# Bias as product rows, row scale in the gelu, and the residual split between VectorE and POOL in an int8 feed-forward

**Trace summary.** The page is one execution under the profiler, slowest core; times in us unless marked ns, Lnnn a source line. Parts: engine busy times, 40 slices in busy tenths (PEclk is TensorE's granted clock), DMA queues, the critical chain, the costliest instruction groups (busy, mean ns, idle before and its releaser), DMA issues. The chain is left out here.

```text
span 7785.2 us, 175567 instructions
## 1 busy us (share of the span) xinstructions
PE 6061.6 (78%) x58872; PEld 3909.2 (50%) x58872; DVE 4178.9 (54%) x7888; ACT 3570.7 (46%) x9034; POOL 2375.7 (31%) x3452
## 2 busy tenths in 40 slices
PE   4788878887887989999999772247783237699999
PEld 3555545553334667777777541124452114344454
DVE  4388867776884124343433557667566767511111
ACT  0266634444553124443444339976327986411111
POOL 0277645554552000000000445521345531111110
PEclk9899989996556999999999995569995559899999
DMA  4400011110002531111111123322233322200000
GB/s 137 149 0 0 0 43 44 44 44 17 0 0 75 193 108 37 36 37 40 36 37 37 77 90 112 110 75 72 92 132 108 112 88 71 68 10 9 9 9 12
DMA packets 354139, 461.53 MB, mean 59 GB/s; under 512 B 120064, under 2 KB 229696, under 8 KB 353760
## 3 DMA queue, kind: packets, MB, share of 16 engines
q1 hardware_dynamic: 330464, 433.68, 18.2%
q10 hardware_dynamic: 23552, 26.23, 0.9%
HBM read 264.71 MB, written 195.05 MB: 59 GB/s over the span
## 5 line engine op out<-in xcount | busy, mean ns | idle before, releaser
L2068 ACT ACTIVATE junk<-ps,bias,const 128x128 bf16<-128x128 f32 x2048 | 959.3, 1332 | 6.2 <-DVE bias L2022 6.2
L2068 ACT ACTIVATION_READ_ACCUMULATOR junk<-ps,bias,const 128x1 f32 x2048 | 937.2, 1078 | 0.0
L2097 PE MATMUL ps<-kT,qT 32*128 32x128 bf16 x2048 | 157.7, 302 | 673.7 <-ACT qT L2081 440.1
L2004 POOL TENSOR_SCALAR nat<-nat,const 128x288 f32<-128x288 f32 x384 | 544.6, 1427 | 408.0 <-DMA nat<-qkv_dram 392.7
L2332 PE MATMUL ps<-actT,wu 128*128 128x512 f32 x1152 | 515.9, 600 | 3.4 <-ACT actT L2314 3.4
L2305 ACT ACTIVATE gel<-ps,bu 128x512 f32<-128x512 f32 x144 | 92.0, 684 | 808.1 <-PE ps L2339 808.1
L2097 PEld LDWEIGHTS ps<-kT,qT 32*128 32x128 bf16 x2048 | 88.5, 124 | 742.8 <-ACT junk L2068 700.3
L2618 POOL COPY row<-x 128x288 f32 (+1 forms) x128 | 54.8, 429 | 1295.2 <-PE ps L2730 1294.8
L2019 DVE TENSOR_REDUCE negm<-ps 128x8 f32<-128x1024 f32 x256 | 313.5, 1225 | 253.8 <-PE ps L2097 253.8
L348 POOL TENSOR_TENSOR row<-row,gain 128x288 f32<-128x288 f32 x320 | 254.2, 794 | 527.4 <-DVE row L343 527.4
L2671 ACT ACTIVATE P<-ps 128x2048 f32<-128x2048 f32 x128 | 240.4, 1878 | 352.3 <-PE ps L2714 352.3
(11 more groups left out here) (286 smaller groups left out, 15752.7 us busy)
## 6 DMA issues: line engine op xcount, KB each, us to landing
qkv_dram<-nat SPq DMA_DIRECT2D x128, 432.0 KB, 2.4
nat<-qkv_dram SPq DMA_DIRECT2D x128, 432.0 KB, 3.3
q_dram<-hd SPq DMA_DIRECT2D x128, 384.0 KB, 2.4
v_dram<-vs SPq DMA_DIRECT2D x64, 512.0 KB, 3.6
hd<-q_dram SPq DMA_DIRECT2D x128, 256.0 KB, 2.6
hv<-v_dram SPq DMA_DIRECT2D x128, 136.0 KB
v_dram<-vs ACTq DMA_DIRECT2D x32, 512.0 KB, 3.2
hd<-v_dram SPq DMA_DIRECT2D x64, 256.0 KB, 2.7
```

The source lines that it names most:

```text
L2004: last = g.tensor_scalar(r, r, const[:, 3 + m:4 + m], const[:, 8 + m:9 + m], ALU.mult, ALU.max)
L2068: last = act.activation(junk[:, n, :], ps[:, 2 * h + b_, 128 * c:128 * c + 128], ACT.Exp, bias=bias[:, u, n:n + 1], scale=const[:, 6:7], a ...
L2097: last = pe.matmul(ps[:, j, 128 * c:128 * c + 128], qT[r, u, c, :], kT[r, u, c, :], start=True, stop=True, skip_group_check=True)
```

**Timings so far.**

| what | value |
|---|---|
| measured time, median of 3 runs | 7784.55 us (7783.2 to 7786.44) |
| the profiled execution, its own time | 7787.0 us |
| span of the profiled execution | 7785.2 us |
| busy in the whole span: PE / DVE / ACT / POOL | 78% / 54% / 46% / 31% |
| first and last gelu of the feed-forward start at | 1829.5 us and 2428.3 us |
| mean of one DVE scale step L1700, 128x1152 | 1351 ns |
| mean of one DVE bias step L1703, 128x1152 | 1419 ns |
| mean of the DVE steps L1709 and L1711, 128x288 | 451 and 610 ns |
| mean of one gelu L1744, 128x1152 | 1164 ns |

**Computes.**

```python
def quant_act(x):
    s = max(abs(x), axis=-1) / 127.0 + 1e-08
    q = clip(round(x / s), -127.0, 127.0)
    return (q, s, sum(q, axis=-1))

def quant_linear(q, s, qsum, w, b):
    sw = (max(w, 1) - min(w, 1)) / 255.0 + 1e-08
    zw = round(-min(w, 1) / sw) - 128.0
    qw = clip(round(w / sw[:, None]) + zw[:, None], -128.0, 127.0)
    acc = einsum('bnk,ok->bno', q, qw) - qsum * zw
    return acc * (s * sw) + b

h = layer_norm(x, ln3_g, ln3_b, 1e-05)      # rows of 288
q8, s, sm = quant_act(h)
h = quant_linear(q8, s, sm, wfc1, bfc1)     # 288 -> 1152
h = gelu(h, approximate=False)
q8, s, sm = quant_act(h)
x = x + quant_linear(q8, s, sm, wfc2, bfc2) # 1152 -> 288
```

**Modification.** The division of work is redone in three places. The bias of the first layer, divided by the weight scale, is cut into three bf16 parts, stored to DRAM and loaded into six further rows of the first layer's weights; POOL writes the reciprocal of the row scale, in bf16 parts, into six further columns of the rounded row. The VectorE step that multiplied by the row scale and added the bias is taken out, and the gelu gets the row scale as its `scale`, from a copy `s2` that POOL makes. VectorE's two steps on the second layer's product become one, and POOL adds the bias and that product to x in two steps.

```diff
--- before.py
+++ after.py
@@ -1629,10 +1629,16 @@
             with ExitStack() as st:
                 s = norming(st, True)
                 a = rounding(st, "na", C)
+                a.int8 = sb(st, "na_int12", [128, 2, CA + NCOR], BF16)
+                K = FF // 128
+                sw9 = sb(st, "sw9", [128, K])
+                b9 = sb(st, "b9", [128, K])
+                b9p = sb(st, "b9p", [128, 3, K], BF16)
+                s2 = sb(st, "s2", [128, 2])
+                rest = sb(st, "rest", [128, 1])
                 b = rounding(st, "ha", FF)
                 actT = sb(st, "actT", [128, 2, NC, 128], BF16)
                 swu = sb(st, "swu", [128, FF])
-                bu = sb(st, "bu", [128, FF])
                 swd = sb(st, "swd", [128, C])
                 bd = sb(st, "bd", [128, C])
                 raw = sb(st, "raw", [128, FF])
@@ -1644,13 +1650,20 @@
                     def _(sp):
                         loads(sp, [(s.gain[:], t["L0_xattn_ln3_g"].partition_broadcast(128)),
                                    (s.shift[:], t["L0_xattn_ln3_b"].partition_broadcast(128)),
-                                   (bu[:], t["L0_xattn_bfc1"].partition_broadcast(128)),
+                                   (sw9[:], sw_dram[6 * C:6 * C + FF].rearrange("(p k) -> p k", k=K)),
+                                   (b9[:], t["L0_xattn_bfc1"].rearrange("(p k) -> p k", k=K)),
                                    (bd[:], t["L0_xattn_bfc2"].partition_broadcast(128)),
                                    (swu[:], sw_dram[6 * C:6 * C + FF].partition_broadcast(128)),
                                    (swd[:], sw_dram[ROWS:ROWS + C].partition_broadcast(128))])
+                        sp.wait_ge(b_parts, 1)
+                        sp.dma_start(bsw_dram.rearrange("m (p k) -> p m k", k=K), b9p[:], allow_slow_non_contiguous=True).then_inc(b_stored, 16)
+                        sp.wait_ge(b_stored, 16)
+                        loads(sp, [(w8[CA - 256 + r:CA - 256 + r + 1, 2, 6 * C:6 * C + FF], bsw_dram[m:m + 1])
+                                   for r, m in enumerate((0, 1, 2, 0, 1, 0))])
                         sp.wait_ge(loaded, load_n[0])
 
-                    ready_loads = load_n[0]
+                    rows_loads = load_n[0]
+                    ready_loads = load_n[0] - 16 * NCOR
 
                     @block.gpsimd
                     def _(g):
@@ -1670,10 +1683,30 @@
                             if N:
                                 norm_pool_b(g, i + 3, w, s)
                             if T_:
+                                hold(g)
+                                g.tensor_tensor(xb(i - 1), xb(i - 1), bd[:], ALU.add).then_inc(x_bias.up(), 1)
+                                g.wait_ge(*x_bias.after(i - 1))
+                                hold(g)
                                 g.wait_ge(*y_res.after(i - 1))
-                                g.tensor_tensor(xb(i - 1), y[:], bd[:], ALU.add).then_inc(x_new.up(), 1)
+                                hold(g)
+                                g.tensor_tensor(xb(i - 1), xb(i - 1), y[:], ALU.add).then_inc(x_new.up(), 1)
                             if N:
-                                round_pool(g, i + 3, w, a, C, n_int, n_hi, n_cor)
+                                j = i + 3
+                                round_pool(g, j, w, a, C, n_int, n_hi, n_cor)
+                                if later(j, 2):
+                                    g.wait_ge(*ff_gelu.after(j - 2))
+                                    hold(g)
+                                g.tensor_copy(s2[:, w:w + 1], a.s[:, w:w + 1])
+                                one = a.rs[:, w:w + 1]
+                                g.tensor_copy(a.int8[:, w, CA:CA + 3], one.broadcast_to((128, 3))).then_inc(rs_1.up(), 1)
+                                g.wait_ge(*rs_1.after(j))
+                                g.tensor_tensor(rest[:], one, a.int8[:, w, CA:CA + 1], ALU.subtract).then_inc(rs_2.up(), 1)
+                                g.wait_ge(*rs_2.after(j))
+                                hold(g)
+                                g.tensor_copy(a.int8[:, w, CA + 3:CA + 5], rest[:].broadcast_to((128, 2))).then_inc(rs_3.up(), 1)
+                                g.wait_ge(*rs_3.after(j))
+                                g.tensor_tensor(a.int8[:, w, CA + 5:CA + 6], rest[:], a.int8[:, w, CA + 3:CA + 4],
+                                                ALU.subtract).then_inc(rs_parts.up(), 1)
                         sweep(g, body)
 
                     init = step_n[0]
@@ -1682,6 +1715,12 @@
                     def _(v):
                         v.wait_ge(loaded, ready_loads)
                         v.wait_ge(step, init)
+                        link(v, v.reciprocal(sw9[:], sw9[:]))
+                        link(v, v.tensor_tensor(b9[:], b9[:], sw9[:], ALU.mult))
+                        for m in range(2):
+                            link(v, v.tensor_copy(b9p[:, m], b9[:]))
+                            link(v, v.tensor_tensor(b9[:], b9[:], b9p[:, m], ALU.subtract))
+                        v.tensor_copy(b9p[:, 2], b9[:]).then_inc(b_parts, 1)
 
                         def body(i, u, N, F, S, A, T_):
                             k, w = i + 1, 1 - u
@@ -1699,20 +1738,15 @@
                                     v.wait_ge(*ff_gelu.after(k - 1))
                                 v.tensor_tensor(raw[:].rearrange("p (a n) -> p a n", a=3), ps[:, 1:4, 0:384],
                                                 swu[:].rearrange("p (a n) -> p a n", a=3), ALU.mult).then_inc(ff_sw.up(), 1)
-                                v.wait_ge(*ff_sw.after(k))
-                                v.scalar_tensor_tensor(out=raw[:], in0=raw[:], scalar=a.s[:, w:w + 1], in1=bu[:],
-                                                       op0=ALU.mult, op1=ALU.add).then_inc(ff_bias.up(), 1)
                             if T_:
                                 v.wait_ge(*ff_down.after(i - 1))
                                 if later(i, 2):
                                     v.wait_ge(*x_new.after(i - 2))
-                                v.tensor_tensor(y[:], ps[:, 6, 0:C], swd[:], ALU.mult).then_inc(y_sw.up(), 1)
-                                v.wait_ge(*y_sw.after(i - 1))
-                                v.scalar_tensor_tensor(out=y[:], in0=y[:], scalar=b.s[:, w:w + 1], in1=xb(i - 1),
-                                                       op0=ALU.mult, op1=ALU.add).then_inc(y_res.up(), 1)
+                                v.scalar_tensor_tensor(out=y[:], in0=ps[:, 6, 0:C], scalar=b.s[:, w:w + 1], in1=swd[:],
+                                                       op0=ALU.mult, op1=ALU.mult).then_inc(y_res.up(), 1)
                             if N:
-                                if S:
-                                    v.wait_ge(*ff_bias.after(k))
+                                if later(i + 3, 2):
+                                    v.wait_ge(*rs_parts.after(i + 1))
                                 round_vector(v, i + 3, w, s.row[:, w, :], a, normed, n_amax, n_s, n_rs, n_round, n_int)
                         sweep(v, body)
 
@@ -1734,14 +1768,15 @@
                                 act.wait_ge(*act_turned.after(i + 2))
                                 if later(i, 0):
                                     act.wait_ge(*ff_up.after(i))
-                                turned_copy(act, actT[:, u], 0, True, act_up, CA)
+                                turned_copy(act, actT[:, u], 0, True, act_up, CA + NCOR)
                             if A:
                                 round_scalar(act, i, u, b, FF, t_round, t_int, ff_turned)
                             if S:
-                                act.wait_ge(*ff_bias.after(k))
+                                act.wait_ge(*ff_sw.after(k))
+                                act.wait_ge(*rs_parts.after(k))
                                 if later(k, 2):
                                     act.wait_ge(*t_round.after(k - 2))
-                                act.activation(hg[:, w], raw[:], ACT.Gelu).then_inc(ff_gelu.up(), 1)
+                                act.activation(hg[:, w], raw[:], ACT.Gelu, scale=s2[:, w:w + 1]).then_inc(ff_gelu.up(), 1)
                             if N:
                                 round_scalar(act, i + 3, w, a, C, n_round, n_int, act_turned)
                         sweep(act, body)
@@ -1763,13 +1798,14 @@
                                 last.then_inc(ff_turned.up(), 1)
                             if F:
                                 pe.wait_ge(*n_cor.after(i + 2))
+                                pe.wait_ge(*rs_parts.after(i + 2))
                                 if later(i, -1):
                                     pe.wait_ge(*act_up.after(i + 1))
-                                turn(pe, 0, a.int8[:, u], True, CA).then_inc(act_turned.up(), 1)
+                                turn(pe, 0, a.int8[:, u], True, CA + NCOR).then_inc(act_turned.up(), 1)
                             if T_:
```

(10 more changed lines are left out.)

**After the run.** Change in run time: -0.23%.

| | before | after |
|---|---|---|
| median of 11 runs | 7784.88 us (7775.56 to 7790.77) | 7768.02 us (7759.35 to 7775.18) |
| span of the profiled execution | 7785.2 us | 7769.4 us |
| first and last gelu start | 1829.5 / 2428.3 us | 1829.7 / 2409.6 us |
| time per tile (last less first, over 63) | 9.505 us | 9.205 us |

The ratio is 0.9977, 95% interval 0.9968 to 0.9986: 16.9 us less. In the profiled executions the first gelu starts 0.2 us later, the last 18.7 us earlier, and the span is 15.8 us shorter, so the gain arises in the tile loop.

A forecast was written before the change was run, and what follows sets the result against it. A ring through three engines, none full, was to bound each tile: 9.52 - 1.0 + 0.83 = 9.35 us, 61 times 0.17 = 10 us less, with the start about even. Predicted 7774 us, range 7742 to 7803.

The forecast's parts named there:

- The correction as the link of the ring that the change shortens: First block's feed-forward: POOL's hidden correction, 1.20 us under VectorE's bias step against 0.20 on the other tile; 1.0 us expected back.
- The forecast's picture of the ring: Feed-forward tile loop: waits through ScalarE, POOL and VectorE, returning over POOL's corrections, TensorE's turn and ScalarE's copy, close the 9.52 us period.
- The five small operations: Added on POOL between the corrections and the turn, one every 0.33 us: about 1.4 us with the first one shorter.
- The slack of ScalarE: ScalarE's 0.57 us waiting for VectorE absorbs part of the five POOL operations; the other 0.83 us go into the ring.
- POOL's extra addition to x: Extra POOL addition of 0.8 us to x in the tile loop, said to fall into POOL's idle time.
- The strongest way to the other side: POOL's five operations meet VectorE's steps as the correction did and take 2.2 us: 10.15 us per tile, 7823 us.
- The start of the stage: A 590 KB broadcast load goes; a store, six row loads and seven small VectorE steps come: about even.

**Why the prediction was right, and which of its terms were not.**

The forecast was 7774 us for a kernel that was to gain 10 us, and 7768.02 was measured, a gain of 16.9. The period of a tile is closed by a ring of waits: ScalarE rounds the hidden row, POOL makes its correction columns and then the gain and shift of a newer row, VectorE rounds that row, and the work comes back to ScalarE before it can round the next hidden row. The main cause of the gain is a collision in this ring that went away. VectorE's bias step, with two operands in SBUF, held up POOL's correction of the hidden row, which took 1.20 us and takes 0.20 now. That 1.0 us per tile lay in the ring. Most of it was given back by POOL's new operations, and 0.30 us per tile stayed (9.505 to 9.205), 63 times that being 18.9 us.

**The correction as the link of the ring that the change shortens: right.** The forecast named POOL's correction, made slow by the bias step, as the link, and the bias step itself as none. It was shown by keeping the bias step and moving only its second operand to PSUM: the step still took 1.42 us, the correction under it fell from 1.20 to 0.20 us, and the kernel before went from 7790.4 us, its median beside the experiments, to 7733.1 us. Less work on VectorE was not what counted.

The trace agrees here with the Trainium skill, "SBUF — State Buffer", section "Who interferes with whom": a VectorE instruction with two SBUF inputs contends with a GpSimd instruction that reads SBUF, while one with at most one SBUF input, outside the two-port modes, does not. In the kernel before, the correction started 0.28 us after the bias step and ended 0.06 us after its end. The scale step, which reads PSUM and one SBUF operand, let the correction run in 0.20 us.

The forecast's picture of the ring was not exact in one point. It led the ring from VectorE's rounding of the new row back to ScalarE over POOL's corrections, TensorE's turn and ScalarE's copy of the turned row. That way did not yet close the ring of the kernel before. There ScalarE, done with the copy, waited in 41 steps of 41 for VectorE's rounding of the hidden row, 29.0 us in all. Both ways share the hidden correction, so its 1.0 us counts on either. The change made the way over the turn the longer one, and ScalarE no longer waits for VectorE.

**The five small operations: in the ring, as said, but sized at 1.4 us; they took 1.27.** That is the growth of the time from the correction to the turn, 0.29 to 1.56 us. With four of the five left out of the changed kernel and the six columns zero, a tile took 8.85 us for 9.205, so they do cost. What came back is bounded by the way over VectorE's rounding of the hidden row, which an estimate from the ring's terms puts at 8.84 us (9.62 - 1.00 - 0.10 + 0.32).

**The slack of ScalarE: sized at 0.57 us, it was 0.80.** The slack is the time that ScalarE, done with the copy of the turned row, still waited for VectorE in the kernel before. The 0.57 was the idle time in one row. Over 41 steps that wait is 29.0 us, 0.71 us each, and ScalarE starts a step about 0.1 us before the one in front of it has ended. The time from the start of the copy to the start of the hidden rounding fell from 0.96 to 0.16 us. So 0.47 us per tile went into the ring, and not the 0.83 of the forecast.

**POOL's extra addition to x "falls into idle time": wrong, and it was the step that failed.** POOL had the time, but the addition of the bias pushes the addition of the product to where VectorE rounds the new row. One of the two then waits for the other: in 26 of 52 steps VectorE's step took 0.99 to 1.00 us and POOL's 0.79 or 0.80, in the other 26 VectorE's took 0.37 and POOL's 0.94 or 0.95. So VectorE's step went from 0.37 to a mean of 0.68 us, POOL's from 0.79 to 0.87, and VectorE's is in the ring (+0.32 us per tile). With the bias addition left out of the changed kernel, the step was back at 0.37 us, a tile took 8.91 us for 9.205, and the time was 7746.5 us. With the one step on the second layer's product and POOL's two additions put alone into the kernel before, VectorE's rounding was at 0.68 us again and the time rose from 7790.4 to 7803.0 us.

The same section of "SBUF — State Buffer" in the Trainium skill counts `tensor_scalar` among the operations that can enter a two-port mode and then contend with GpSimd. The rounding step is a `tensor_scalar`, and here it went up to 1.00 us beside POOL. In which mode it ran no trace shows.

**Left out of the forecast:** without the second residual step on VectorE, POOL's shift step meets no two-operand step (0.89 to 0.79 us), 0.10 us per tile less. Put together: -1.00 for the correction, -0.10 for the shift, +0.32 for the collision at the rounding, +1.27 for the small operations, -0.80 of slack used and -0.03 at the turn are -0.34 us in the steady state. The forecast had -0.17. Its misses went both ways: 0.36 us too much charged for the small operations and the slack (0.83 for 0.47), nothing for the collision at the rounding (0.32 us), and nothing for the 0.13 us gained at the shift and the turn. The first two nearly cancel, so that the time came out 6 us from the forecast is in part luck.

**The strongest way to the other side,** that the five operations are blocked by VectorE as the correction was, did not come. Four of them kept 0.19 us each; the last, L1708, has a mean of 0.28 us and took 0.82 in 7 steps of 52, beside VectorE's rounding of the hidden row, which takes as long.

**The start of the stage** was forecast as about even, and the first gelu starts 0.2 us later.

**What to carry to other kernels.**

An operation that takes several times as long as its twin elsewhere is the first to look at: ask what the other engine was doing in just that time and where its operands lay. Moving one operand to PSUM gave 57 us without removing any work (with 384 of the 1152 biases, used three times, so not yet a kernel with the right result), where the whole change gave 17. Before you hand work to an engine because it is idle, place it in the timeline, also what it pushes back, and read the slack as a mean over many steps and not from one row.

**What the runs showed that I had not expected.**

- The collision is mutual, and who pays goes with a few hundredths of a microsecond between the starts. In the 52 steps of the changed kernel between 1900 and 2380 us, POOL paid whenever the profile has VectorE's rounding 0.07 or 0.08 us ahead of POOL's addition, and VectorE paid whenever it was 0.03 or 0.04 us ahead, as at 2145.07 and 2145.10 us. One step earlier VectorE was 0.08 us ahead and POOL paid:

```profile
2136.23 0.37 DVE L367 TENSOR_SCALAR na_magic<-row,na_rs 128x288 f32<-128x288 f32 x1
2136.31 0.95 POOL L1692 TENSOR_TENSOR x<-x,y 128x288 f32 x1 [0.29 <-POOL x L1687]
```

- POOL's one-column addition of epsilon, L335, rose from 0.23 to a mean of 0.62 us in the changed kernel, because the small operations push it under VectorE's rounding of the hidden row; with four of them left out it was back at 0.23. VectorE waited 37.1 us over 43 steps for the factor made from it, but that wait is off the ring.
- VectorE from 86% to 72% busy moved the time by 0.2%; VectorE at 93% went with the fastest kernel of all, the one with the bias in PSUM.
- The gelu with its scale from a column takes 1255 ns and not 1164, also off the ring.
